# Attention with its window epilogue split into deferred pieces and its exp tiles cut from four to two

## What was changed

In both attentions:

- there are two exp tiles instead of four, and the wait of exp for the pv that read its tile is gone;
- pv runs one chunk behind qk instead of two: TensorE's order is qk(n), pv(n-1);
- the epilogue of a window is cut into pieces (five in layer 1, six in layer 0), which are put into the next window of the same head, one piece behind each odd chunk (1, 3, 5, ...); after a head's fourth window all pieces are run at once.

The piece s2 holds both the reciprocal and ScalarE's wait for it. Apart from this, ScalarE gets a drain behind each of 64 activations (after L1146) and each of 32 (after L1297) in the first feed-forward.

The core of the diff, from layer 0 (layer 1 has the same without s5's matmuls, and its last piece is ScalarE's bias write):

```diff
             e_sb = [ph3.enter_context(sbt(f"e0_sb{i}", [128, 1024], BF16))
-                    for i in range(4)]
+                    for i in range(2)]
...
-            pvrd = {0: 0, 1: 0, 2: 0, 3: 0}
+            pend = []
...
                         s_.wait_ge(stt.h, qk_done[sc])
-                        s_.wait_ge(stt.h, pvrd[sc % 4])
-                        ss.inc(s_.activation(e_sb[sc % 4][:, :],
+                        ss.inc(s_.activation(e_sb[sc % 2][:, :],
...
                     emit_qk(0)
                     emit_exp(0)
-                    emit_qk(1)
-                    emit_exp(1)
-                    for sc in range(2, NC_):
+                    for sc in range(1, NC_):
                         emit_qk(sc)
                         emit_exp(sc)
-                        emit_pv(sc - 2)
-                    emit_pv(NC_ - 2)
+                        emit_pv(sc - 1)
+                        if sc % 2 == 1 and pend:
+                            pend.pop(0)()
                     emit_pv(NC_ - 1)
...
+                        def s1():
+                            s_.wait_ge(stt.h, stt.n)
+                            ss.inc(s_.copy(den_row[0:1, :],
+                                           PS[64:65, pb:pb + 2, :].rearrange("p a t -> p (a t)")))
+                            st["den"] = ss.n
+
+                        def s2():
+                            v_.wait_ge(ss.h, st["den"])
+                            sv.inc(v_.reciprocal(den_row[0:1, :], den_row[0:1, :]))
+                            st["rec"] = sv.n
+                            s_.wait_ge(sv.h, st["rec"])
+                            ss.inc(s_.copy(u_sb[:, :],
+                                           PS[0:65, pb:pb + 2, :].rearrange("p a t -> p (a t)")))
+                            st["u"] = ss.n
+
+                        def s3():
+                            t_.wait_ge(ss.h, st["u"])
+                            stt.inc(t_.matmul(PS[0:65, pb, :], ones_f1[0:1, 0:65],
+                                              den_row[0:1, 0:512], start=True, stop=True))
+                            stt.inc(t_.matmul(PS[0:65, pb + 1, :], ones_f1[0:1, 0:65],
+                                              den_row[0:1, 512:1024], start=True, stop=True))
+                            st["bc"] = stt.n
+
+                        def s4():
+                            v_.wait_ge(stt.h, st["bc"])
+                            sv.inc(v_.tensor_tensor(z_bf[:, :], u_sb[:, :],
+                                                    PS[0:65, pb:pb + 2, :].rearrange("p a t -> p (a t)"),
+                                                    op=ALU.mult))
+                            ep_state[w % 2] = sv.n
+                            st["z"] = sv.n
...
+                        return [s1, s2, s3, s4, s5, s6]
+                    pend.extend(mk())
+                while pend:
+                    pend.pop(0)()
                 qread[h % 2] = stt.n
...
@@ -1147,6 +1189,7 @@
                     ss.inc(ins)
+                    ss.inc(s_.drain())
...
```

More of the change, by code:

```diff
@@ L660, in emit_pv @@
                                             v4[:, sc, h % 2, 0:65],
-                                            e_sb[sc % 4][:, half * 512:(half + 1) * 512],
+                                            e_sb[sc % 2][:, half * 512:(half + 1) * 512],
                                             start=(sc == 0), stop=(sc == NC_ - 1))
                         stt.inc(ins)
-                        pvrd[sc % 4] = stt.n
                     qk_done, ex_done = {}, {}
@@ L668, in mha_attn_core @@
                     emit_exp(0)
-                    emit_qk(1)
-                    emit_exp(1)
-                    for sc in range(2, NC_):
+                    for sc in range(1, NC_):
                         emit_qk(sc)
                         emit_exp(sc)
-                        emit_pv(sc - 2)
-                    emit_pv(NC_ - 2)
+                        emit_pv(sc - 1)
+                        if sc % 2 == 1 and pend:
+                            pend.pop(0)()
                     emit_pv(NC_ - 1)
-                    s_.wait_ge(stt.h, stt.n)
@@ L678, in mha_attn_core @@
[L678 to L695, removed]
@@ L696, in mha_attn_core, with mk, s5 @@
-                    p0 = (h % 2) * 64
-                    ss.inc(s_.activation(y_pair[p0:p0 + 64, wl], u_sb[:, :], AF.Identity,
-                                         bias=bias_slice(bv_name, h // 2, p0, p0 + 64)))
+                    def mk(w=w, pb=pb, wl=wl, h=h):
+                        st = {}
+                        def s1():
[9 more added lines that the diff above has]
+                            ss.inc(s_.copy(u_sb[:, :],
+                                           PS[0:64, pb:pb + 2, :].rearrange("p a t -> p (a t)")))
+                            st["u"] = ss.n
+                        def s3():
+                            t_.wait_ge(ss.h, st["u"])
+                            stt.inc(t_.matmul(PS[0:64, pb, :], ones_f1[0:1, 0:64],
+                                              den_row[0:1, 0:512], start=True, stop=True))
+                            stt.inc(t_.matmul(PS[0:64, pb + 1, :], ones_f1[0:1, 0:64],
+                                              den_row[0:1, 512:1024], start=True, stop=True))
+                            st["bc"] = stt.n
+                        def s4():
+                            v_.wait_ge(stt.h, st["bc"])
+                            sv.inc(v_.tensor_tensor(u_sb[:, :], u_sb[:, :],
+                                                    PS[0:64, pb:pb + 2, :].rearrange("p a t -> p (a t)"),
+                                                    op=ALU.mult))
+                            ep_state[w % 2] = sv.n
+                            st["y1"] = sv.n
+                        def s5():
+                            s_.wait_ge(sv.h, st["y1"])
+                            p0 = (h % 2) * 64
+                            ss.inc(s_.activation(y_pair[p0:p0 + 64, wl], u_sb[:, :],
+                                                 AF.Identity,
+                                                 bias=bias_slice(bv_name, h // 2, p0, p0 + 64)))
+                        return [s1, s2, s3, s4, s5]
@@ L911, in mla_attn @@
[L911 to L937, removed]
@@ L938, in mla_attn, with mk, s1, s2 @@
-                    ep_ss[w % 2] = ss.n
+                    def mk(w=w, pb=pb, wl=wl, h=h):
+                        st = {}
+                        def s1():
+                            s_.wait_ge(stt.h, stt.n)
+                            ss.inc(s_.copy(den_row[0:1, :],
+                                           PS[64:65, pb:pb + 2, :].rearrange("p a t -> p (a t)")))
+                            st["den"] = ss.n
+                        def s2():
+                            v_.wait_ge(ss.h, st["den"])
+                            sv.inc(v_.reciprocal(den_row[0:1, :], den_row[0:1, :]))
+                            st["rec"] = sv.n
+                            s_.wait_ge(sv.h, st["rec"])
+                            ss.inc(s_.copy(u_sb[:, :],
+                                           PS[0:65, pb:pb + 2, :].rearrange("p a t -> p (a t)")))
+                            st["u"] = ss.n
+                        def s3():
+                            t_.wait_ge(ss.h, st["u"])
+                            stt.inc(t_.matmul(PS[0:65, pb, :], ones_f1[0:1, 0:65],
+                                              den_row[0:1, 0:512], start=True, stop=True))
+                            stt.inc(t_.matmul(PS[0:65, pb + 1, :], ones_f1[0:1, 0:65],
+                                              den_row[0:1, 512:1024], start=True, stop=True))
+                            st["bc"] = stt.n
+                        def s4():
+                            v_.wait_ge(stt.h, st["bc"])
+                            sv.inc(v_.tensor_tensor(z_bf[:, :], u_sb[:, :],
+                                                    PS[0:65, pb:pb + 2, :].rearrange("p a t -> p (a t)"),
+                                                    op=ALU.mult))
+                            ep_state[w % 2] = sv.n
+                            st["z"] = sv.n
+                        def s5():
+                            t_.wait_ge(sv.h, st["z"])
+                            for half in range(2):
+                                stt.inc(t_.matmul(PS[0:64, pb + half, :],
+                                                  wvuT[:, h * 64:(h + 1) * 64],
+                                                  z_bf[:, half * 512:(half + 1) * 512],
+                                                  start=True, stop=True))
+                            st["up"] = stt.n
+                        def s6():
+                            s_.wait_ge(stt.h, st["up"])
+                            p0 = (h % 2) * 64
+                            ss.inc(s_.copy(y_pair[p0:p0 + 64, wl],
+                                           PS[0:64, pb:pb + 2, :].rearrange("p a t -> p (a t)")))
```

(2 more changed lines are left out.)

## The program it belongs to

```python
# layer 0: keys and values are one 64-wide latent shared by all heads
q = (c_q @ w_qk.T + b_qk).reshape(b, t, H, KV).transpose(0, 2, 1, 3)
scores = jnp.einsum('bhtd,bsd->bhts', q, c_kv) * scale
attn = jax.nn.softmax(scores, axis=-1)
v = (c_kv @ wv_u.T + bv_u).reshape(b, t, H, HD).transpose(0, 2, 1, 3)
y = jnp.einsum('bhts,bhsd->bhtd', attn, v)
...
# layer 1: q, k and v of its own for each head
scores = jnp.einsum('bhqd,bhkd->bhqk', q, k)
attn = jax.nn.softmax(scores, axis=-1)
out = jnp.einsum('bhqk,bhkd->bhqd', attn, v)
```

## Where the time went without the edit

| | |
|---|---|
| time, median of 3 runs | 17440.01 us (17426.59 to 17456.08) |
| profiled execution: its time, its span | 17427.58 us, 17426.0 us |
| busy share: PE, DVE, ACT | 60%, 23%, 37% |
| exps of layer 0 (L878) and layer 1 (L646) | 2048 each, 1980.4 and 1974.8 us busy, mean 1021 ns each |
| reciprocals (L914 and L681) | 64 each, 6541 ns each |
| attention core of layer 0, 900 to 4700 us: PE, ACT busy | 2838.56 us, 2250.65 us |
| attention core of layer 1, 10800 to 14500 us: PE, ACT busy | 2609.41 us, 2047.49 us |
| layer 0: two windows of one head, from one result write (L936) to the one after the next | 2919.62 to 3019.07 us |
| layer 1: one window, from one denominator copy (L678) to the next | 12694.21 to 12742.57 us |
| ACT writes ahead of the two new drains | L1146 x64, 798 ns each; L1297 x32, 3800 ns each |

### Its profile

One profiled execution on the slowest core, in us unless ns is written; L12 is line 12 of the kernel. 1 busy time (PEld: TensorE's weight loads), 2 busy tenths in 40 slices (PEclk: granted clock), 3 DMA queues, 4 the chain that ended last, 5 costly groups with the idle time before them and its releaser, 6 DMA issues.

```text
span 17426.0 us, 117491 instructions; the slowest of 8 cores (17356.9 to 17426.0 us)
## 1 busy us (share of the span) xinstructions
PE 10406.0 (60%) x33388; PEld 3580.7 (21%) x33388; DVE 4055.9 (23%) x4966; ACT 6454.6 (37%) x9550; POOL 211.6 (1%) x265
## 2 busy tenths in 40 slices
PE   4477777777721344444444456677777777666664
PEld 1222222222201111111111112222222222122222
DVE  2012222222332233333333430022212222310000
ACT  1265555555401222332223302355565555300111
POOL 0000000000000000000000000000000000000000
PEclk8677777777755566666666677777777777789776
DMA  1200000000023211001110022200000000045332
GB/s 53 65 10 4 4 3 4 2 4 4 5 74 109 85 32 32 12 20 32 32 32 23 9 84 81 68 8 8 4 8 8 8 8 7 12 164 177 90 85 78
DMA packets 668863, 673.77 MB, mean 39 GB/s; under 512 B 440101, under 2 KB 572374, under 8 KB 651806
## 3 DMA queue, kind: packets, MB, share of 16 engines
q1 hardware_dynamic: 371990, 479.55, 8.9%
q10 hardware_dynamic: 279680, 134.24, 2.8%
q0 software_dynamic: 16592, 52.47, 1.2%
HBM read 521.50 MB, written 148.90 MB: 38 GB/s over the span
## 4 chain that ended last, share of the span: by engine, by line
PE 34%; ACT 24%; DVE 15%; DMA 15%; issue 7%; DVEq 2%; ACTq 1%; SPq 1%; POOLq 0%
ACT e_sb L878 7%; ACT e_sb L646 7%; PE PS L634 3%; DMA cslab<-scr_qw 3%; DVE den_row L914 2%; DVE den_row L681 2%; PE PS L866 2%; DMA wch<-F_w 2%; PE PS L892 2%; PE PS L659 2%; PE PS L1401 2%; PE PS L1231 2%; DVE XT L453 2%; DMA woh<-scr_wo 2%; DMA webf<-F_W 2%
## 5 line engine op out<-in xcount | busy, mean ns | idle before, releaser
L878 ACT ACTIVATE e_sb<-PS 128x1024 bf16<-128x1024 f32 x2048 | 1980.4, 1021 | 164.2 <-PE PS L866 155.0
L646 ACT ACTIVATE e_sb<-PS 128x1024 bf16<-128x1024 f32 x2048 | 1974.8, 1021 | 157.3 <-PE PS L634 148.2
L634 PE MATMUL PS<-qaug,kaug 65*128 65x512 bf16 x4096 | 1347.7, 416 | 150.0 <-ACT e_sb L646 103.1
L866 PE MATMUL PS<-qaug,ckvT 65*128 65x512 bf16 x4096 | 1358.5, 419 | 82.3 <-ACT qaug L851 45.5
L892 PE MATMUL PS<-e_sb,ckv_tok 128*65 128x512 bf16 x4096 | 1305.9, 402 | 22.4 <-ACT e_sb L878 22.4
L659 PE MATMUL PS<-e_sb,v 128*65 128x512 bf16 x4096 | 1297.4, 400 | 22.6 <-ACT e_sb L646 22.6
L914 DVE RECIPROCAL den_row<-den_row 1x1024 f32<-1x1024 f32 x64 | 418.6, 6541 | 2470.1 <-ACT den_row L911 2470.1
L681 DVE RECIPROCAL den_row<-den_row 1x1024 f32<-1x1024 f32 x64 | 418.6, 6541 | 2406.0 <-ACT den_row L678 2406.0
L1401 PE MATMUL PS<-XT,cslab 128*128 128x512 bf16 x2048 | 574.7, 443 | 312.6 <-DMA cslab<-scr_qw 310.3
L443 PE MATMUL PS<-y_pair,wtp 128*128 128x512 bf16 x1024 | 597.0, 586 | 219.2 <-DVE XT L453 153.1
L453 DVE TENSOR_TENSOR XT<-XT,PS 128x512 f32<-128x512 f32 x896 | 576.8, 685 | 144.0 <-PE PS L443 143.0
(11 more groups left out here) (338 smaller groups left out, 11343.3 us busy)
## 6 DMA issues: line engine op xcount, KB each, us to landing
wch<-F_w SPq DMA_DIRECT2D x64, 512.0 KB, 3.4
wch<-F_w SPq DMA_DIRECT2D x16, 2048.0 KB, 8.1
cslab<-scr_qw POOLq DMA_DIRECT2D x128, 256.0 KB, 3.6
cslab<-scr_qw ACTq DMA_DIRECT2D x128, 256.0 KB, 3.3
webf<-F_W SPq DMA_DIRECT2D x32, 1024.0 KB, 5.1
webf<-F_W ACTq DMA_DIRECT2D x32, 1024.0 KB, 5.3
webf<-F_W SPq DMA_DIRECT2D x64, 512.0 KB, 3.3
webf<-F_W ACTq DMA_DIRECT2D x64, 512.0 KB, 3.5
```

The source lines that it names most:

```text
L634: ins = t_.matmul(PS[:, sb_ + half, :], kaug[:, sc * 128:(sc + 1) * 128], qaug[:, w * 1024 + half * 512: w * 1024 + (half + 1) * 512], sta ...
L646: ss.inc(s_.activation(e_sb[sc % 4][:, :], bank(sb_, 2).rearrange("p a t -> p (a t)"), AF.Exp))
L866: ins = t_.matmul(PS[:, sb_ + half, :], ckvT[:, sc * 128:(sc + 1) * 128], qaug[:, w * 1024 + half * 512: w * 1024 + (half + 1) * 512], sta ...
L878: ss.inc(s_.activation(e_sb[sc % 4][:, :], bank(sb_, 2).rearrange("p a t -> p (a t)"), AF.Exp))
```

## On the chip

The kernel now needs 1.6% more time.

The changed kernel takes 17728.94 us (median of 8 runs, 17718.63 to 17740.39) against 17446.31 us before (8 runs on the same chips): ratio 1.0164, 95% interval 1.0153 to 1.0175. It is slower by 283 us. Its profiled execution spans 17728.9 us on the slowest core.

The account below looks back on a forecast made before the run. The prediction took ScalarE's exps to bound the attention in full stride. About 320 us over 32 heads and perhaps 10 for drains gave 17440 + 330 = about 17770 us, taken as 17750, between 17450 and 18050.

Parts of the forecast that it names:

- that loop: Attention: exp 1.02 us, 0.17 to TensorE, pv 0.43, qk 0.59, about 0.1 back; 2.3 us per two chunks, 1.14 a chunk.
- the 700 us forecast: Shorter attention pipeline: 5 to 6 us lost a window, over 128 windows roughly 700 us.
- the prediction's sum: Whole kernel: 17440 + 330 = about 17770 us, from about 320 us over 32 heads and perhaps 10 us for drains.
- stand 4.8 us for the reciprocal: Deferred epilogue: the 6.54 us reciprocal starts after chunk 1, only two exps cover it, ScalarE stands about 4.8 us.
- pause for nearly 6 us: Deferred epilogue: TensorE idles nearly 6 us, so the spreading matmuls run at half clock, 3.6 us, ahead of the next scores.
- A window that carries an epilogue: Attention window with three copies and colder chunks: about 50.5 us, against 49.7 and 48.4 us by the table.
- 9 to 11 us a head: Both attentions, fourth epilogue staying serial: 9 to 11 us more per head, over 32 heads about 320 us.
- The price of the 96 drains: ScalarE drains in the first feed-forward: perhaps 10 us added.
- The reason given for the cold clock: TensorE's pause in the deferred epilogue, nearly 6 us, is longer than the 4 us after which the clock fell before.
- its way to the other side: Attention: short pause holds clock or loop nears 1.05 us a chunk; near 17150 us; faster by over 0.2% given 0.17.
- the fast rival: The way to the other side: clock holds, some 3 us saved in each of 96 windows, half the 700 us saved.

## Looking back

### Why the prediction was right, and where its parts were off

The prediction was 17750 us, slower, against 17729 us measured.

**The main cause is the shorter pipeline, and the runs show it.** With pv one chunk behind the scores, the scores of chunk n+1 stand in TensorE's order behind a pv that waits for the exp of chunk n-1. The prediction added up that loop (exp, hand-over to TensorE, pv, scores, hand-over back) to 2.3 us for two chunks; the trace shows two exps every 2.29 us, where before a chunk took 0.96 us. ScalarE, which set the pace, now waits 1390 us ahead of its exps instead of 322. The shorter pipeline alone, with the old serial epilogue, took 18105.8 us, 653 us above the kernel before, against the 700 us forecast. With the longer pipeline put back and the deferred epilogue kept, the changed kernel took 16996.8 us, 732 us less.

**The deferral does gain, but less than the shorter pipeline costs.** With the longer pipeline, deferring the epilogue was worth 456 us; with the short one 377 us (18105.8 to 17728.9), which is what the prediction's sum leaves for it (700 + 10 - 330 = 380). The prediction had ScalarE stand 4.8 us for the reciprocal, because two exps can't cover 6.54 us; it stood 4.77 us. It had TensorE pause for nearly 6 us and then run at half clock; the pause was 5.67 us and the clock was 0.50 behind it. A window that carries an epilogue was forecast at 50.5 us; it takes 50.5 us in layer 0 and 50.3 to 50.6 in layer 1. That this fits to 0.1 us is in part luck, as the prediction does not write out how the 50.5 comes about. With ScalarE's wait and the pieces behind it moved six chunks later, from chunk 3 to chunk 9, the changed kernel took 17053 us in place of 17729.

**The sum was 47 us high.** The kernel got 283 us slower, the sum said 330. It put the cost at 9 to 11 us a head; the time from the first to the last reciprocal of an attention grew, per head, by 7.2 us in layer 0 and 10.5 in layer 1. The price of the 96 drains, 10 us, was a guess, and no run settles it: the time between the attentions, where they sit, is 6601.5 us after and 6609.2 before, and differs by some 50 us from core to core in either kernel.

**The reason given for the cold clock was incomplete.** The prediction blamed TensorE's pause, longer than the 4 us after which the clock had fallen before, and its way to the other side assumed that a shorter pause would keep the clock up. In the changed kernel the clock did fall within the pause. But with the wait moved to chunk 9 TensorE's pause was 0.79 us, and the clock fell all the same in each of the 96 windows, behind the float32 matmuls of K=1 that spread the reciprocal (one row of weights). With the wait moved and those matmuls left out it fell to 0.50 in none of the 96, and a window went from 45.35 to 40.2 us, of which the matmuls' own 1.9 us explain less than half. With half the reciprocal left out the pause shrank from 5.67 to 2.47 us and the clock fell in all 96 windows too, so a pause well under 4 us did not save it either. This had no bearing on the forecast, since in the changed kernel the clock was at 0.50 in all 96 windows when the spreading began, but it made the fast rival look nearer than it was: a shorter pause does not hold the clock while the spreading is there.

### What to carry to other kernels

When two engines hand tiles back and forth, write down for the slowest one the loop of waits that runs through the other engine's queue, and divide it by the chunks it covers: here it was 2.29 us over two chunks, 1.145 us a chunk, against 0.96 us of work, and a pipeline one chunk shorter cost more (653 us) than hiding an epilogue earned (456 us). A deferred piece should not hold both the long operation and the busy engine's wait for it; put the wait as many chunks later as the operation lasts, which was worth 676 us here. Change the depth and the deferral separately, or the gain of one is hidden in the loss of the other.

### What was not expected of the hardware

TensorE's clock fell to half while the engine was working. In the changed kernel with ScalarE's wait moved to chunk 9, scores and pv with pauses of 0.3 to 0.8 us stood ahead of the fall, then the two float32 matmuls with one row of weights (1.9 us for both at full clock). Between 0.8 and 4.1 us after they began the granted clock was at 0.50, in 96 of 96 windows, and it stayed there for some 3 to 10 us. Without those matmuls it fell in 0 of 96, with the same pause of 0.79 us left in place. The spreading is not the only thing that does it: where no spreading stood near, at the border between two windows, the clock fell behind pauses of 1.08 us at most in the run without those matmuls, and such falls stand in the traces of all the changed kernels, but on no core of the kernel before. The Trainium skill (TensorE: Matmul & The Clock Gate, section "What's actually happening") says that the throttled clock is the default and activity releases it, and names an idle window as what brings it back. The traces of the kernels before and after agree with that, with pauses of TensorE of 9 and 5.67 us; with the wait moved to chunk 9 the clock fell behind a pause of only 0.79 us, and there the measurement decides. Which trait of the spreading matmuls counts, their type or their single row, was not tried, nor why small pauses bring the clock down at some borders and not at others.
